# Cross attention's output projection in two halves with integer rows, a new order into the second attention, and 26 unread products

### What does this kernel compute?

```python
def _dyn_quant(x):
    s = jnp.maximum(jnp.max(jnp.abs(x), axis=-1, keepdims=True) / 127.0, EPS)
    q = jnp.clip(jnp.round(x / s), -127.0, 127.0)
    return (q, s)
def _w8a8_linear(x, w, b):
    qx, sx = _dyn_quant(x)
    qw, sw = _quant_weight(w)
    y = jnp.einsum('bnc,oc->bno', qx, qw) * (sx * sw[:, 0])
    return y + b
...
o = o.transpose(0, 2, 1, 3).reshape(B, N, C)      # output of the cross attention
return _w8a8_linear(o, wo, bo)
...
x = x + _L1_xattn_ref(_layernorm(x, axis=-1), ...)
x = x + _L1_ffn_ref(_layernorm(x, axis=-1), ...)
# _L1_ffn_ref: h = rms(x, ln_w); q, k, v = h @ wq, wk, wv; rope on q and k;
# causal attention of 32 query heads over 8 key heads; x = x + o @ wo; experts
```

### Which lines change?

It does the following.

1. The rounding of `work` for the output projection goes in two halves of four tiles. The first half's steps stand between the last copies of the cross attention in VectorE's list. The rounded integers are no longer multiplied back; they are turned as they are, ScalarE takes off the constant `INT_ROUND` while it copies to float16, no low half is made, and the projection is four matmuls to a tile. The row scale is applied where the product is added to x. The bias is added to x by GpSimd, in eight pieces, ahead of the last batch's four experts.
2. Statistics, root and norm also go by halves.
3. The residual `xn` is made by ScalarE, with scale and bias that GpSimd makes (`residual_scale`); the first `add_attention` waits for it.
4. `cut_lo` is six instructions of 256 columns, not one of 1536, for all sixteen experts.
5. The sides into the second attention come in the order key 0, query 0, key 1, query 1, values; turning starts after the fourth projection, and the first scores stand before the last three turns. The value copies and the first exponentials are placed to match.
6. 26 products that nobody reads: 7 after the first half's projection, 14 after the second's, 5 after the turning with index 3.

```diff
-    first = [(KEY, 0), (KEY, 1), (1, 0), (1, 1), (VAL, 0), (VAL, 1)]
+    first = [(KEY, 0), (1, 0), (KEY, 1), (1, 1), (VAL, 0), (VAL, 1)]
...
-SIDE_BANK = [(7, 6, 5, 2, 1, 0)[n] if n < FIRST_SIDES else 7 for n in range(len(SIDE))]
+SIDE_BANK = [(7, 0, 5, 6, 1, 2)[n] if n < FIRST_SIDES else 7 for n in range(len(SIDE))]
...
-    order = [(0, 0, -1, 4, "act"), (0, 1, -1, 3, "vec"), (1, 0, -1, 4, "act"), (1, 1, -1, 3, "vec"),
-             (2, 0, -1, 4, "act"), (3, 0, -1, 3, "vec")]
+    order = [(0, 0, -1, 4, "act"), (0, 1, -1, 3, "vec"), (1, 0, -1, 4, "act"), (2, 0, -1, 3, "act"),
+             (2, 1, -1, 4, "vec"), (3, 0, -1, 3, "vec")]
...
             def cut_lo(n):
                 cut = cut_target(n)
-                nc.gpsimd.tensor_tensor(cut[:, EW:2 * EW], e_raw[raw_buffer(n)], cut[:, 0:EW], ALU.subtract)\
-                    .then_inc(e_cut_ready, 1)
+                for at in range(0, EW, D):
+                    last = nc.gpsimd.tensor_tensor(cut[:, EW + at:EW + at + D], e_raw[raw_buffer(n)][:, at:at + D],
+                                                   cut[:, at:at + D], ALU.subtract)
+                last.then_inc(e_cut_ready, 1)
...
                 cross_k_lo(b)
+                if b == B - 1:
+                    for t in range(T):
+                        nc.gpsimd.tensor_tensor(x[:, t, :], x[:, t, :], bo[:, :], ALU.add).then_inc(pool_added, 1)
...
+            def root_of_both(c):
+                ts = slice(c * TC, (c + 1) * TC)
+                pool.wait_ge(stats_ready, 4 + c)
+                link(nc.gpsimd.tensor_scalar(shifted[:, ts], meanvar[:, ts, 1], 1.0 + LN_EPS, LN_EPS * LN_EPS,
+                                             ALU.mult, ALU.add))
+                nc.gpsimd.tensor_tensor(rstd2[:, ts], shifted[:, ts], half_neg[:, ts], ALU.pow).then_inc(rstd_ready, 1)
...
+            residual_scale()
...
-            split_hi(2, None)
+            for c in range(CHUNKS):
+                for k in range(KB):
+                    act.wait_ge(blocks_transposed, 8 + c * KB + k + 1)
+                    nc.scalar.activation(xt_hi[:, k, c * CHUNK:(c + 1) * CHUNK], ps[:, 4 * c + k, :], ACT.Identity,
+                                         bias=neg_round[:, 0:1], scale=1.0).then_inc(xt_hi_ready, 1)
             split_hi(3, ln_w)
+            act.wait_ge(rstd_ready, 6)
+            for t in range(T):
+                nc.scalar.activation(xn[:, t, :], x[:, t, :], ACT.Identity, bias=shifted[:, t:t + 1],
+                                     scale=rstd[:, t:t + 1]).then_inc(residual_made, 1)
...
+            def add_projected(c):
+                vec.wait_ge(pool_added, T + (c + 1) * TC)
+                for t in range(c * TC, (c + 1) * TC):
+                    vec.wait_ge(xo_out, t // 2 * 2 + 2)
+                    nc.vector.scalar_tensor_tensor(x[:, t, :], ps[:, 4 * c + 2 + t % TC // 2, (t % 2) * D:(t % 2) * D + D],
+                                                   wdq[:, t:t + 1], x[:, t, :], ALU.mult, ALU.add).then_inc(xo_added, 1)
+                    if t % TC:
+                        vec.wait_ge(xo_added, t)
+                        stat(t - 1, x)
...
                     nc.vector.tensor_copy(xpt[:, u % 2, 0, :], ps[:, 4, :]).then_inc(x_pt, 1)
+                    if not more and u == XU - 3:
+                        o_maximum(0)
+                    if not more and u == XU - 2:
+                        o_scale(0)
+                        o_scaled(0, 2)
+                if not more:
+                    o_scaled(2, TC)
+                    o_rounded(0)
...
-            vec.wait_ge(x_normed, T + 1)
-            q8(work, work, T, amax, recip, dq, src_ready)
-            link(nc.vector.tensor_tensor(x[:, :, :], x[:, :, :], bo[:, :].unsqueeze(1).broadcast_to([P, T, D]), ALU.add))
-            split_lo(2, None)
...
+            o_maximum(1)
+            o_scale(1)
+            o_scaled(TC, T)
+            o_rounded(1)
+            add_projected(0)
+            add_projected(1)
+            both_norms(0)
+            both_norms(1)
             split_lo(3, ln_w)
...
+            rope_whole(0)
+            rope_whole(1)
+            rope_whole(2)
+            turned_tokens(1)
+            rope_whole(3)
+            score_max(0)
+            turned_tokens(4)
+            turned_tokens(5)
...
-            transpose_tokens(2, work)
+            turn_rounded(0)
+            project_o(0)
+            keep_busy(7)
+            turn_rounded(1)
+            project_o(1)
+            keep_busy(14, 4)
+            transpose_tokens(3, work)
+            keep_busy(5, 4)
             pe.wait_ge(xt_ready, 12)
...
-            for n in sides_at(-1):
+            for n in range(4):
                 project(n)
             pe.wait_ge(kb_zeroed, TB)
-            for r in turns_at(-1):
+            turn_tokens(0)
+            turn_tokens(1)
+            project(4)
+            turn_tokens(2)
+            project(5)
+            a_score(0)
+            for r in range(3, FIRST_TURNS):
                 turn_tokens(r)
```

More of the change, by code:

```diff
@@ new lines, in o_scaled, with o_rounded @@
+            def o_scaled(first, end):
+                for t in range(first, end):
+                    last = nc.vector.tensor_scalar(work[:, t, :], work[:, t, :], recip[:, t:t + 1], 127.0,
+                                                   ALU.mult, ALU.min)
+                link(last)
+            def o_rounded(c):
+                for t in range(c * TC, (c + 1) * TC):
+                    last = nc.vector.tensor_scalar(work[:, t, :], work[:, t, :], -127.0, INT_ROUND, ALU.max, ALU.add)
+                last.then_inc(src_ready, 1)
```

151 lines of the change are left out of this document (85 added, 66 removed).

### What does the profiler show before the change?

One profiled execution on the slowest core, in us unless ns is written; L12 is line 12 of the kernel. 1 busy time (PEld: TensorE's weight loads), 2 busy tenths in 40 slices (PEclk: granted clock), 3 DMA queues, 4 the chain that ended last, 5 costly groups with the idle time before them and its releaser, 6 DMA issues.

```text
span 785.4 us, 16334 instructions
## 1 busy us (share of the span) xinstructions
PE 619.3 (79%) x5400; PEld 429.1 (55%) x5400; DVE 565.5 (72%) x1930; ACT 435.1 (55%) x1213; POOL 468.9 (60%) x424
## 2 busy tenths in 40 slices
PE   0258998478888846679799989999998799999970
PEld 0124666256666634456567667667785346666640
DVE  5999758968878977687668758877875855555545
ACT  4923532158868821356656666686682227766640
POOL 1051753258977942278859868876844247777750
PEclk9998998789999976799989999999999979999995
DMA  9500130227546530022512342240251923333428
GB/s 304 195 1 1 54 108 1 76 67 232 162 124 197 162 121 1 1 41 41 74 51 53 59 90 43 42 81 15 55 175 59 361 53 95 108 106 108 104 84 267
DMA packets 83467, 78.05 MB, mean 99 GB/s; under 512 B 49408, under 2 KB 75776, under 8 KB 82880
## 3 DMA queue, kind: packets, MB, share of 16 engines
q1 hardware_dynamic: 78880, 64.39, 28.5%
q0 software_dynamic: 4512, 12.71, 5.6%
HBM read 47.53 MB, written 18.55 MB: 84 GB/s over the span
## 4 chain that ended last, share of the span: by engine, by line
PE 44%; DVE 21%; POOL 13%; ACT 10%; issue 7%; DMA 2%; SPq 1%; ACTq 0%; DVEq 0%; POOLq 0%
PE ps L2117 8%; PE ps L1825 7%; PE ps L2023 4%; PE ps L2140 4%; ACT arena L1064 4%; PE ps L2006 3%; POOL arena L838 3%; PE ps L2039 3%; POOL arena L832 2%; ACT arena L980 2%; PE ps L1790 2%; PE ps L1882 2%; PE ps L1749 2%; DVE xt_lo L1285 1%; PE ps L2129 1%
## 5 line engine op out<-in xcount | busy, mean ns | idle before, releaser
L838 POOL TENSOR_TENSOR arena<-arena,tiny 128x512 f32<-128x512 f32 x64 | 95.4, 1491 | 60.3 <-DVE tiny L1525 60.1
L1064 ACT ACTIVATE arena<-arena,tiny 128x128 f32<-128x128 f32 (+1 forms) x256 | 112.5, 443 | 2.0 <-DVE tiny L1513 1.8
L1513 DVE CUSTOM_DVE_ANT_0 arena<-ps,causal 128x128 f32<-128x128 f32 (+1 forms) x256 | 75.9, 352 | 19.0 <-issue 18.9
L1825 PE MATMUL ps<-arena,xt_hi 128*128 128x512 f16 (+1 forms) x224 | 65.8, 380 | 13.7 <-ACT arena L1024 8.5
L2117 PE MATMUL ps<-arena 128*128 (+1 forms) x282 | 68.7, 380 | 1.5 <-issue 0.6
L873 POOL DMA_INDIRECT arena<-h_store,arena x47 | 46.1, 982 | 33.5 <-DVE arena L1644 19.5
L1521 DVE COPY arena<-ps 128x512 f32<-128x512 f32 x64 | 44.2, 691 | 26.5 <-PE ps L2006 24.0
L2023 PE MATMUL ps<-arena 128*64 128x128 f32 x768 | 56.1, 280 | 9.0 <-DVE arena L1529 5.4
L1658 DVE SCALAR_TENSOR_TENSOR ps<-ps,arena 128x256 f32<-128x256 f32 x47 | 20.3, 433 | 55.3 <-ACT arena L1114 55.3
L879 POOL DMA_INDIRECT y_store<-arena x47 | 46.5, 990 | 19.7 <-issue 11.9
L980 ACT ACTIVATE arena<-arena 128x256 f32<-128x256 f32 x128 | 54.6, 504 | 2.7 <-DVE arena L1402 2.6
(11 more groups left out here) (295 smaller groups left out, 1715.7 us busy)
## 6 DMA issues: line engine op xcount, KB each, us to landing
e_store<-arena SPq DMA_DIRECT2D x13, 768.0 KB, 4.3
arena<-e_store SPq DMA_DIRECT2D x13, 768.0 KB, 9.5
work<-w_dram SPq DMA_DIRECT2D x27, 256.0 KB, 4.6
xn<-w_dram SPq DMA_DIRECT2D x21, 256.0 KB, 4.7
arena<-w_gate_up_t_dram SPq DMA_DIRECT2D x2, 1024.0 KB, 9.1
arena<-wq_dram SPq DMA_DIRECT2D x2, 1024.0 KB, 8.5
arena<-wo_dram SPq DMA_DIRECT2D x2, 1024.0 KB, 5.7
work<-y_store SPq DMA_DIRECT2D x8, 256.0 KB, 5.0
```

What stands on the lines that cost most here:

```text
L838: nc.gpsimd.tensor_tensor(p, p, arec[:, u % 4, :].unsqueeze(2).broadcast_to([P, GH, L]), ALU.mult)\
L1064: nc.scalar.activation(p, p, ACT.Exp, bias=anm[:, u % 4, h:h + 1], scale=-1.0, accum_out=asum[:, u % 4, h:h + 1]).then_inc(a_exp, 1)
L1513: last = nc.vector.tensor_tensor_reduce(ap_[u % 4][:, h, 0:L], head_scores(u, h), causal[:, S - L:S], 1.0, 3.4e38, ALU.add, ALU.min, anm[: ...
L1825: last = mm(dst, l, r, start=(n == 0), stop=(n == 3 * len(pairs) - 1))
```

### How long did it take before?

| | us |
|---|---|
| median of 3 runs | 789.37 (788.52 to 789.77) |
| the profiled execution's own time | 787.26 |
| its span | 785.4 |
| TensorE busy | 619.3 (79%) |
| VectorE busy | 565.5 (72%) |
| GpSimd busy | 468.9 (60%) |
| ScalarE busy | 435.1 (55%) |

### What did the forecast say?

Bound: one long chain of waits from VectorE's rounding to the loop's first rope, 53 us. Gains 7.0 + 6.7 less 2.0 give 11.7: 787.3 to 775.6 profiled, median 777.7 us, range 769.0 to 784.5.

### Faster or slower?

Faster: a run takes 1.7% less time than it did.

The median fell from 788.94 us (788.17 to 789.77, 4 runs) to **775.34 us** (774.65 to 776.03, 4 runs): a ratio of 0.9827, with 0.981 to 0.9844 as its 95% interval. The forecast was 777.7, in a range of 769.0 to 784.5. The profiled execution took 775.84 with a span of 774.0, so the two traces differ by 11.4 us and the medians by 13.6; profiled executions lie anywhere among the runs of their kernel.

What follows compares the result with a forecast made beforehand.

Steps and rivals of the forecast that it cites:

- GpSimd's list: Cross attention's last batch: eight additions at 0.69 us, 5.5 in all; an expert's low part in six pieces 3.75 for 3.08.
- VectorE meets GpSimd: Rounding beside GpSimd's experts: each scaling or rounding takes 0.8 us instead of 0.27 and 0.21; 7.8 us of blocking.
- The 8th copy: Cross attention's last batch: VectorE's copy of the 8th tile starts 1.3 us late, behind small scales and two scalings.
- The power beside the norms: Root's power on GpSimd beside VectorE's norms: 0.3 us charged; by the skill's page 1.0 to 2 us later.
- From the rounded half to the first side: Second half rounded at 293.1, second attention's first side at 305.7 instead of 312.73, low clock reckoned: gain 7.0 us.
- From the first side to the loop: Second attention, first projected side to the loop's first rope: 15.5 us instead of 22.2; gain 6.7, 1.4 of it clock.
- Small pieces in the loop, 2.0: Second attention: three experts' low parts on the chain, each 0.67 us more in six pieces: loss 2.0 us.
- Median: Whole kernel: median of the runs 2.1 us above the profiled execution, so 777.7 from 775.6.
- Rival (a): Rounding beside GpSimd: VectorE and GpSimd don't block as assumed; gain 20.3 us, 769.1; chance 0.25, wholly or by half.
- (b): Into the second attention: the new order gives nothing since ScalarE is late; gain 5.0 us, 784.4; chance 0.16.
- (c): GpSimd's pieces of 256 cost more; kernel slower from 0.82 us each; chance, with sums of small losses, 0.05 slower.
- (d): TensorE's clock stays low through the projections: 3 to 4 us, inside the range; no chance of its own given.

Runs made afterwards that it cites:

- light_experts: Changed kernel, but GpSimd prepares only 8 columns of each of the four experts in the cross attention's last batch (output wrong): 769.42 us, ratio 0.9757 to the kernel before.
- no_unread: Changed kernel without the 26 unread products: 778.19 us, ratio 0.9873 to the kernel before.
- best2: Changed kernel with ScalarE rounding, low parts in one instruction, bias added in the second and third batch, VectorE copying the loop's values: 760.22 us, ratio 0.9637 to before.
- values_vec: Changed kernel, but VectorE and not ScalarE copies the value sides in the second attention's loop: 767.65 us, ratio 0.9734 to the kernel before.
- pieces_only: Kernel before with only the low part of every expert in six pieces: 793.88 us, ratio 1.0077 to the kernel before.
- values_late: Changed kernel, but in the second attention's loop ScalarE copies value sides in the next unit, as before: 777.08 us, ratio 0.987 to the kernel before.
- round_act: Changed kernel, but ScalarE scales and rounds in one activation a tile, with 4 unread products in place of 7: 768.12 us, ratio 0.975 to the kernel before.
- old_order: Changed kernel with the second attention's sides, turns, first scores and value copies ordered as before: 783.14 us, ratio 0.9914 to the kernel before.
- residual_vec: Changed kernel with the residual made by VectorE, ahead of the first rope, and not by ScalarE: 774.53 us, ratio 0.9823 to the kernel before.
- best1: Changed kernel with ScalarE rounding, low parts in one instruction, and the bias added in the second and third batch: 765.18 us, ratio 0.9724 to the kernel before.
- whole_lo: Changed kernel with an expert's low part in one instruction of 1536 columns, as before: 774.0 us, ratio 0.9788 to the kernel before.

### Why was the prediction right, point by point?

- **GpSimd's list**: right to 0.1 us for the additions (0.69 each) and the pieces (0.64). The last expert ended at 294.7; forecast 292.8, and everything from c6 on stood 2.7 later in this trace.
- **VectorE meets GpSimd**: the mechanism was right, and the small scales block as I had assumed. The reduce was undisturbed, as assumed. The size was a little high: 0.67 for an instruction, not 0.8, and 6.9 us in all by light_experts for 7.8. The 8th copy came 1.2 us late (1.3). Counted from c6, the second half was rounded at 18.95, forecast 19.7.
- **The power beside the norms**: forecast 0.3, measured nothing. In the rows of after GpSimd's 1.06 us from 302.18 runs beside four norms that took 1.35 from 301.66, where 4 x 0.335 is 1.34. The prediction read the 0.3 of before off the wrong instruction: the first seven of the eight norms ran 0.32 us apart, six of them beside the power, and only the last was long, beside GpSimd's first fill. Its row, and GpSimd's:

```profile
308.26 0.70 DVE L1462 TENSOR_SCALAR work<-x,meanvar,rstd 128x256 f32<-128x256 f32 x1
```

```profile
308.20 0.61 POOL L818 MEMSET arena<- 128x512 f16 x1
```

In the new order both fills (303.19 and 303.65) fall on the second half's norms, which took 1.83 for the 1.34 of the sum: 0.5 us that the prediction left out, in every kernel with the halves. The rule of the Trainium skill (page "SBUF — State Buffer", section "SBUF: two separate sides"), by which the engine that comes second is blocked for the whole instruction, holds for the scalings and roundings and for the fills, and doesn't hold for the power: by it the four norms would have ended some 0.7 us later, an estimate from the power's end at 303.24 and the 0.15 by which a blocked instruction ends behind GpSimd's. The measurement decides, and why the power doesn't block stays open.
- **From the rounded half to the first side**: the end was right (31.92 from c6; forecast 32.3), partly by luck, since two steps on the way were not and their errors cancel. I had reckoned with the low clock for the second turning and projection, since TensorE would stand 4.1 us. It stood 0.26 us: the first half's projection ran at the low clock until 292.5 and the seven unread products, low too, to 295, and the granted clock rose at that moment. The products gave 2.1 us here. So the second aggregate ended 25.6 us from c6, where I had 27.1. Behind it I was too low: 6.3 us to the first side, forecast 5.2. Of the 1.1, 0.5 are the fills above and 0.4 lie in the turning, copies and low halves (2.94 for 2.5).
- **From the first side to the loop**: 15.78 for 15.5. But its gain is made up differently: order 5.7, where I had 5.3; all the rest 0.7, where I had 1.4 for the clock alone and gave it to the products. By no_unread the first sides have the high clock in either case. In this order ScalarE's residual saves 0.8, which I had at nought to 0.5 of cost. So the right size of this stretch is partly luck too.
- **Small pieces in the loop, 2.0**: the price was right (0.72 by three, and 2.16 between best2 and values_vec), and the loop's forecast of 2.0 longer was wrong (0.8 shorter), since two things were left out: a late piece also makes TensorE's wait for the value copy longer (0.7 of the 3.2 us in pieces_only), and the change moves that very copy ahead (4.4 us in values_late). The failing step is that I priced the order of ScalarE's list up to the loop and not inside it.
- **Median**: I took the profiled run's distance from the median of before (2.1) for that of after; there it was -0.5. The forecast for the profiled execution, 775.6, met its 775.84 (by the two errors that cancel), and this made the median's 2.4 too high.

Rival (a) is settled by light_experts and round_act, (b) by old_order and residual_vec. Of (c) the price of a piece, 0.64, keeps it away from the 0.82 from which it decides; yet pieces_only shows that the pieces did harm in before's order. (d) did come true for the first half and was cured for the second.

What stays open: why the start of the program, which the change leaves alone but for one small fill, takes up to 3.7 us more in some traces, with a granted clock there that differs (0.81 to 0.95 in the first 100 us) but doesn't order them: values_late, with 0.86, has the earliest first copy of all; and what, beside the waits, decides whether the clock dips in the loop.

### What carries over to other kernels?

When a chain on VectorE is moved beside GpSimd's work, price each of its instructions of the kinds that were held up here (scaling and rounding of SBUF tiles, down to 128 x 4) at the GpSimd instruction that it will stand behind, whatever its own size, and leave the reduce at its own time; cutting GpSimd's work small only shares the waits out, and moving the operation to an engine that doesn't meet GpSimd (here one activation in place of two VectorE instructions) takes them away. In a loop near TensorE's limit look for waits of 4 us for a small copy at the end of another engine's list: they cost their own length, and in most of these traces a lower granted clock around and behind them. And when a change moves an engine's list at one place, compare the whole list, the loop's too.

### What was not expected of the hardware?

- Two engines that block each other took strict turns for whole stretches: 0.67 us for each VectorE instruction beside GpSimd pieces of 0.64, for 128 x 256 and for 128 x 4 alike (L1331, 0.71 and 0.60; L1332, 0.63 and 0.63).
- The same kind of VectorE instruction beside GpSimd's power on 128 x 4 was not held up (1.35 us for four), but beside GpSimd's fills of 128 x 512 float16 it was (1.83 for four).
- ScalarE's activation with scale and bias did the scaling and rounding of 128 x 256 float32 in 0.52 us a tile beside a GpSimd at work.
- Waits of 4.2 and 4.9 us of TensorE within a busy loop came with a granted clock of 0.66 to 0.9 in a 10-us window around them; with waits of 3.5 at most best1 had none of these dips, while whole_lo, with the same longest wait, had four.
- The granted clock rose with products that nobody reads as with others: 0.50 in the window from 293 and 1.00 in the one from 295.
